# Reading query and key rows back during the projection, a shorter maximum prologue, and the router's normalisations on ScalarE

### Which function is being tuned?

```python
def reference(x, Wq, Wk, Wv, ..., L0_ffn_weight):
    x = x + attention(_layernorm(x), Wq, Wk, Wv)
    x = x + ternary(_layernorm(x), L0_ffn_weight)
    x = x + mixture(_layernorm(x), ...)
    x = x + ternary(_layernorm(x), L0_ffn_weight)
    return x

def attention(x, Wq, Wk, Wv):
    q, k, v = (jnp.einsum('bse,hed->bhsd', x, W) for W in (Wq, Wk, Wv))
    scores = jnp.einsum('bhsd,bhtd->bhst', q, k) / jnp.sqrt(dh)
    scores = jnp.where(causal, scores, -jnp.inf)
    out = jnp.einsum('bhst,bhtd->bhsd', jax.nn.softmax(scores, axis=-1), v)
    return out.transpose(0, 2, 1, 3).reshape(b, s, h * dh)

def mixture(h, ...):
    logits = silu(h @ router_w1.T) @ router_w2.T
    rw, sel = top_k(softmax(logits), 2)
    return sum over the two experts of rw * expert(h)
```

### What was edited?

- The rows of batch 0 for the first head group are read back during the projection, 512 tokens at a time after each of the first four blocks, instead of 2048 tokens at once after the sixth block.
- The maximum rows (`max_rows`) are the first transfers of the attention stage. The rows of the other batch, or of the next head group, are read two transfers at a time between the jobs of the weight expansion, instead of twelve at once.
- The first head group has 11 maximum steps in its prologue instead of 32, and a ramp that paces the remaining ones: 17 by tile 4, 41 by tile 12, 73 by tile 24. From tile 24 on the stream stands where it stood before.
- In the router's stage all normalisations are applied by ScalarE; before, those of blocks 8 to 15 were VectorE's.
- The last ternary layer uses the mixture's buffers `h_hi` and `h_lo` for its normalised operands.

The engines' loops are changed alike for the first head group, so those of ScalarE and VectorE are cut here.

```diff
@@ -108,11 +108,10 @@
         self.high_done_s, self.low_done_s = sem(name + "_n_high"), sem(name + "_n_low")
...
-    def place(self, sb, ps, banks, used=None, per=1, ps_t=None):
+    def place(self, sb, ps, banks, used=None, per=1, ps_t=None, xt=None):
...
         self.used, self.per, self.banks = used, per, banks
-        self.xt_hi = sb("xt_hi", [P, 2, KC, 512], F32R)
-        self.xt_lo = sb("xt_lo", [P, 2, KC, 512], F32R)
+        self.xt_hi, self.xt_lo = xt or [sb(n, [P, 2, KC, 512], F32R) for n in ("xt_hi", "xt_lo")]
         self.ps_t = ps("ps_t", [P, banks, KC, 512]) if ps_t is None else ps_t
@@ -200,13 +199,21 @@
...
-def load_qk(sp, env, qk_parts, b, g):
-
-    for t, (buf, split) in enumerate(((env["q"][b], SPLIT_Q), (env["k"][b], SPLIT_K))):
+def load_qk_rows(sp, env, qk_parts, b, g, n):
+
+    t, r = divmod(n, len(SPLIT_Q))
+    buf, split = ((env["q"][b], SPLIT_Q), (env["k"][b], SPLIT_K))[t]
+    src = qk_parts[t, split[r], g * GRP * DH:(g + 1) * GRP * DH, b * SEQ:(b + 1) * SEQ]
+    sp.dma_start(buf[DH * r:DH * (r + 1)], src.rearrange("(j d) t -> d j t", d=DH)).then_inc(env["qk_loaded"][b], 16)
+
+
+def load_qk_block(sp, env, qk_parts, i):
+
+    for t, (buf, split) in enumerate(((env["q"][0], SPLIT_Q), (env["k"][0], SPLIT_K))):
         for r, p in enumerate(split):
-            src = qk_parts[t, p, bass.ts(g, GRP * DH), b * SEQ:(b + 1) * SEQ]
-            sp.dma_start(buf[DH * r:DH * (r + 1)], src.rearrange("(j d) t -> d j t", d=DH))\
-              .then_inc(env["qk_loaded"][b], 16)
+            src = qk_parts[t, p, 0:GRP * DH, bass.ds(i * 512, 512)]
+            sp.dma_start(buf[DH * r:DH * (r + 1), :, bass.ds(i * 512, 512)], src.rearrange("(j d) t -> d j t", d=DH))\
+              .then_inc(env["qk_loaded"][0], 16)
...
@@ -316,11 +323,10 @@
                         sp.wait_ge(low_done, i * 4 + j + 1 + 4)
                         sp.dma_start(dst.rearrange("a p t -> p a t"), part[:, p, j]).then_inc(stored[p], 16)
-                    if left == SBLK // 2 - 2:
-
-                        for j in range(2):
-                            sp.wait_ge(stored[j], (i + 1) * 32 + 64)
-                        load_qk(sp, env, qk_parts, 0, 0)
+                    if i < SBLK // BATCH:
+
+                        sp.wait_ge(stored[p], (i // 2) * 64 + 64 + 64)
+                        load_qk_block(sp, env, qk_parts, i)
...
@@ -462,7 +468,7 @@
               68: [("moments", 0, 4), ("moments", 0, 5)], 69: [("moments", 0, 6), ("root", 0, 4, 3)],
               72: [("apply", 0, 0)], 74: [("apply", 0, 1)]}
-LEAD = 32
+LEAD, FIRST_LEAD = 32, 11
...
@@ -500,17 +506,17 @@
...
-def attention_prologue():
-
-    return with_lifts(max_stream()[:LEAD])
-
-
-def attention_order(final):
+def attention_prologue(lead):
+
+    return with_lifts(max_stream()[:lead])
+
+
+def attention_order(first, final):
...
     stream = max_stream()
-    stream = with_lifts(stream[LEAD:] + ([] if final else stream[:LEAD]))
+    stream = with_lifts(stream[FIRST_LEAD if first else LEAD:] + ([] if final else stream[:LEAD]))
     tiles = [(b, q, u) for b, q in attention_blocks() for u in range(4 * (q + 1))]
@@ -524,6 +530,13 @@
             target = early + (2 * per_batch - early) * (y - last_block) // (per_batch - last_block)
         target += (x // per_batch) * 2 * per_batch
+        if first:
+            late = LEAD - FIRST_LEAD
+            target += late
+            ramp = ((0, 0), (4, 17), (12, 41), (24, 73))
+            for (x0, m0), (x1, m1) in zip(ramp, ramp[1:]):
+                if x0 <= x < x1:
+                    target = min(target, m0 + (m1 - m0) * (x + 1 - x0) // (x1 - x0))
         mine = []
@@ -578,13 +591,19 @@
         ps_o = ctx.enter_context(nc.psum_tensor("at_ps_o", [P, 512], F32))
...
-        prologue, loop_order, final_order = attention_prologue(), attention_order(False), attention_order(True)
+        prologue, first_prologue = attention_prologue(LEAD), attention_prologue(FIRST_LEAD)
+        first_order, loop_order = attention_order(True, False), attention_order(False, False)
+        final_order = attention_order(False, True)
         kinds = [o[0] for o in loop_order]
...
         pro_lifts = sum(o[0] == "lift" for o in prologue)
         n_slot = sum(k in SLOT_KINDS for k in kinds)
+        first_pro = sum(o[0] in SLOT_KINDS for o in first_prologue)
+        first_lifts = sum(o[0] == "lift" for o in first_prologue)
+        assert first_pro % 2 == 0
+        assert first_pro + sum(o[0] in SLOT_KINDS for o in first_order) == n_pro + n_slot
         assert n_pro % 2 == 0 and n_slot % 2 == 0 and n_score % GRP == 0 and n_value % 2 == 0
@@ -611,28 +630,26 @@
                 for j in range(2):
                     sp.wait_ge(env["stored"][j], (SBLK // 2 + 1) * 64)
-                load_qk(sp, env, qk_parts, 1, 0)
                 for b in range(BATCH):
...
                     load_piece(sp, env, 0, job, win_t, wout_t, taps_t)
...
-                def expert(e, last):
-                    for job in range(JOBS):
-                        sp.wait_ge(env["piece_done"], e * JOBS + job + 2)
-                        store_piece(sp, env, e, job)
-                        if job + 2 < JOBS:
-                            load_piece(sp, env, e, job + 2, win_t, wout_t, taps_t)
-                        elif not last:
-                            load_piece(sp, env, e + 1, job + 2 - JOBS, win_t, wout_t, taps_t)
-
-                for g in range(NGRP - 1):
+                for g in range(NGRP):
                     for b in range(BATCH):
-                        expert(g * BATCH + b, False)
-                        sp.wait_ge(valued, item_end(b, g + 1))
-                        load_qk(sp, env, qk_parts, b, g + 1)
-                for b in range(BATCH):
-                    expert((NGRP - 1) * BATCH + b, b == BATCH - 1)
+                        e, other, group = g * BATCH + b, 1 - b, g + b
+                        for job in range(JOBS):
+                            if group < NGRP and 2 * job < QK_DMAS:
+                                if job == 0 and e:
+
+                                    sp.wait_ge(valued, item_end(other, group))
+                                for n in range(2 * job, 2 * job + 2):
+                                    load_qk_rows(sp, env, qk_parts, other, group, n)
+                            sp.wait_ge(env["piece_done"], e * JOBS + job + 2)
+                            store_piece(sp, env, e, job)
+                            after = e * JOBS + job + 2
+                            if after < EXPERTS * JOBS:
+                                load_piece(sp, env, after // JOBS, after % JOBS, win_t, wout_t, taps_t)
                 for j in range(2):
@@ -663,13 +680,13 @@
                     pool.tensor_tensor(nm3[:, :, 2], nm_r[:], nm3[:, :, 1], ALU.subtract).then_inc(nm_ready, 1)
...
-                for n in range(pro_lifts):
+                for n in range(first_lifts):
                     cut_max(n)
...
                 ins.then_inc(v_copied[0], 1)
...
-                def turn(g, order):
+                def turn(g, order, pro_lifts=pro_lifts):
                     n_lift = v = 0
@@ -679,7 +696,7 @@
                             t, odd = divmod(v % (n_value // BATCH), 2)
-                            if t < KTILES and odd and (order is loop_order or b == 0):
+                            if t < KTILES and odd and (order is not final_order or b == 0):
                                 if t == 0:
...
@@ -704,7 +722,7 @@
                     _, b, q, qt, pair, ch = step
                     if (qt, pair, ch) == (0, 0, 0) and q == 0:
-                        pe.wait_ge(qk_loaded[b], (g + 1 + ahead) * QK_DMAS * 16)
+                        pe.wait_ge(qk_loaded[b], (g + 1 + ahead + (0 if b else SBLK // 2 - 1)) * QK_DMAS * 16)
                     diag = ch == q
...
@@ -738,7 +756,7 @@
                 pe.wait_ge(rows_set, BATCH * 16)
...
-                def turn(g, order):
+                def turn(g, order, n_pro=n_pro, pro_lifts=pro_lifts):
                     s = k = v = n_lift = n_turn = 0
@@ -789,14 +807,15 @@
                         k += kind in SLOT_KINDS
...
-                for g in range(NGRP - 1):
+                turn(0, first_order, first_pro, first_lifts)
+                for g in range(1, NGRP - 1):
                     turn(g, loop_order)
...
             def _(act):
...
-                def turn(g, order):
+                def turn(g, order, n_pro=n_pro):
                     s = n = k = 0
...
@@ -1074,7 +1095,10 @@
                 act.activation(w1_hi[:], w1_raw[:], ACT.Copy).then_inc(w1_hi_done, 1)
                 for n in range(2 * SBLK):
-                    if n + 3 < SBLK:
+                    if n + 3 < 2 * SBLK:
+                        before = n + 3 - SBLK
+                        if before >= XN_SLOTS:
+                            act.wait_ge(xn_stored[(norm.base + n + 3) % XN_SLOTS], before // XN_SLOTS * 16)
                         norm.apply(act, n + 3, True)
@@ -1104,11 +1128,6 @@
```

(15 more changed lines are left out.)

### What does the profiler show before the change?

How to read it: one execution, slowest core, us unless ns; L and a number is a source line. 1 busy time by engine, 2 the same in 40 slices (tenths; PEclk the granted TensorE clock), 3 DMA queues, 4 the chain that set the end, 5 groups by cost and what they waited for, 6 DMA issues and landing times. The chain is left out here.

```text
span 1965.6 us, 32506 instructions
## 1 busy us (share of the span) xinstructions
PE 1805.2 (92%) x11313; PEld 1100.0 (56%) x11313; DVE 1165.3 (59%) x1549; ACT 963.0 (49%) x1867; POOL 1001.1 (51%) x1345
## 2 busy tenths in 40 slices
PE   6959999999999999999998764999999999999996
PEld 5713333333333334333332653888888888888885
DVE  5567778787877878778785666333333333333336
ACT  6605666666656666666667530333333333333335
POOL 4715334354254433534544516666666666666644
PEclk9958999999999999999999875999999999999997
DMA  5694265283644727365331543236335663536433
GB/s 176 166 159 133 70 108 161 96 175 100 107 140 101 185 70 144 117 111 161 103 123 44 200 158 152 69 68 202 70 98 171 201 201 70 182 89 203 95 100 91
DMA packets 115205, 254.15 MB, mean 129 GB/s; under 512 B 16142, under 2 KB 63956, under 8 KB 110932
## 3 DMA queue, kind: packets, MB, share of 16 engines
q1 hardware_dynamic: 88924, 205.50, 37.3%
q0 software_dynamic: 26128, 46.59, 10.2%
HBM read 167.06 MB, written 84.97 MB: 128 GB/s over the span
## 5 line engine op out<-in xcount | busy, mean ns | idle before, releaser
L811 ACT ACTIVATE at_probs<-at_ps_s 128x512 f32<-128x512 f32 (+3 forms) x1280 | 595.1, 536 | 387.1 <-PE at_ps_s L757 199.7
L835 DVE TENSOR_REDUCE at_mx<-at_ps_m 128x2 f32<-128x1024 f32 (+3 forms) x640 | 658.3, 1062 | 158.0 <-PE at_ps_m L713 81.2
L1390 PE MATMUL mx_ps_xz<-w_buf,mx_h_hi 128*128 x1420 | 454.4, 401 | 2.6 <-DVE mx_h_lo L1528 2.6
L713 PE MATMUL at_ps_m<-at_k,at_q 96*128 96x512 bf16 (+3 forms) x1280 | 367.6, 360 | 34.7 <-PEq L294 15.3
L757 PE MATMUL at_ps_s<-at_q,at_k 108*128 108x512 bf16 (+3 forms) x1280 | 368.9, 355 | 22.5 <-DVE at_q L853 11.6
L1347 POOL DMA_INDIRECT mx_got<-xn_d,rows_g x284 | 273.4, 963 | 182.8 <-PE mx_ps_ho L1383 106.7
L775 PE MATMUL at_ps_o<-at_probs,at_v 128*32 128x512 f32 (+3 forms) x2560 | 303.4, 546 | 3.7 <-ACT at_o_t L819 1.1
L757 PEld LDWEIGHTS at_ps_s<-at_q,at_k 108*128 108x128 bf16 x1280 | 107.5, 98 | 347.7 <-ACT at_probs L811 245.4
L1390 PEld LDWEIGHTS mx_ps_xz<-w_buf,mx_h_hi 128*128 128x128 f32 x1420 | 258.4, 189 | 55.7 <-issue 3.2
L1390 PE MATMUL mx_ps_xz<-w_buf,mx_h_lo 128*128 x710 | 282.3, 398 | 0.0
L1547 DVE TENSOR_TENSOR mx_a_lo<-mx_ps_ho,mx_a_hi 128x512 fp32r<-128x512 f32 x71 | 49.2, 693 | 314.6 <-ACT mx_a_hi L1507 314.6
(11 more groups left out here) (206 smaller groups left out, 2401.1 us busy)
## 6 DMA issues: line engine op xcount, KB each, us to landing
wexp<-ex_out SPq DMA_DIRECT2D x96, 512.0 KB, 2.9
w_buf<-wexp SPq DMA_DIRECT2D x32, 1536.0 KB, 12.7
ex_raw<-win_t SPq DMA_DIRECT2D x80, 256.0 KB, 4.7
ex_taps<-taps_t SPq DMA_DIRECT2D x64, 256.0 KB, 4.3
qk_parts<-pj_part SPq DMA_DIRECT2D x32, 384.0 KB, 2.8
at_q<-qk_parts SPq DMA_DIRECT2D x48, 256.0 KB, 9.2
at_k<-qk_parts SPq DMA_DIRECT2D x48, 256.0 KB, 20.2
mx_got<-xn_d,rows_g POOLq DMA_INDIRECT x284, 2.7
```

Source lines behind the costliest of these rows:

```text
L713: ins = pe.matmul(ps_m[:, slot, i, 0:width], qb[b][0:QK_ROWS, h, rows:rows + P], kb[b][0:QK_ROWS, h, ch * 512:ch * 512 + width], start=Tru ...
L811: act.activation(probs[:, unit % 2, h, 0:width], ps_s[:, s % S_BANKS, 0:width], ACT.Exp, scale=SCORE_SCALE).then_inc(exped, 1)
L835: dve.tensor_reduce(mx[:, q % 2, qt, 2 * pair:2 * pair + 2, ch], ps_m[:, slot, :, 0:width], AX.X, ALU.max).then_inc(slot_read, 1)
L1390: ins = pe.matmul(out, a[:, h[0], h[1]], z, start=first and k == 0, stop=last and k == 2)
```

### How fast was the old version?

| what | us |
|---|---|
| median of three runs | 1967.35 (1964.05 to 1967.44) |
| the profiled execution | 1967.82, span 1965.6 |
| TensorE, VectorE, ScalarE, GpSimd busy | 1805.2, 1165.3, 963.0, 1001.1 |
| projection, its last TensorE product | ends near 97 |
| attention, first maximum step to last turn | 113.4 to 1093 |
| ternary layer and router, before the choice of experts | 1094 to 1168 |
| DMA between 130 and 140 us, while rows are read back | 1.04 busy, 119 GB/s |
| DMA between 100 and 110 us, the same | 1.03 busy, 116 GB/s |
| DMA between 70 and 80 us, mostly stores | 0.79 busy, 272 GB/s |

### Faster or slower?

Change in run time: -0.52%.

The changed kernel takes 1954.27 us (median of five runs, 1951.61 to 1957.81) against 1965.1 us for the kernel before in the same comparison. The ratio is 0.9948, 95% interval 0.9932 to 0.9964: 10.8 us faster, where 28 us were forecast. The profiled execution has a span of 1953.3 us against 1965.6 us, 12.3 us less.

The account below looks back on a forecast made before the run. It took VectorE as the limit up to tile 24 and in the router's stage. Attention 26 us (after 2 us for uneven pacing) plus router 4 minus projection 2 gave 28 us, so 1939 us, range 1928 to 1953.

Parts of the forecast that it names:

- tile 24 coming 28 us earlier: Batch 0's last query block, beginning at 226.01 us in the kernel before, was to begin near 198 us.
- becomes the limit; at 93% busy it needs 98 us: From 113.4 us to tile 24 in the kernel before, VectorE's 91 us of work was to set the pace.
- TensorE would allow more: its prologue's 29.47 us ran at a granted clock of 0.50.: Up to tile 24, TensorE was to have room beyond VectorE's pace, its prologue having run at a low clock.
- Maximum steps from 99 us: After the projection, TensorE's first maximum step was to start near 99 us instead of 113.43, no longer behind SyncE's stores.
- the added bytes: In the projection, 0.8 MB of rows a block joining 1.5 MB of stores was to cost 2 us.
- The first score behind the maximum rows: The first score, at 153.54 us behind maximum rows and batch 1's rows, was to lose that wait.
- The router, 4 us: In the router's stage, where VectorE was taken as the limit, moving normalisations to ScalarE was to gain 4 us.
- The three applications in the ternary steps: In the router's stage, three applications of 1.37 us each were to leave VectorE's full stretch.
- the later ones lie where TensorE sets the pace: The router stage's later applications were said to lie where TensorE is the limit; four on ScalarE take 2.07 us.
- The shared buffers of the last normalisation: In the last normalisation, sharing buffers was to cost nothing.
- Later blocks keep their pace.: Query blocks after the start of tile 24 were to run at the same pace as before.
- The strongest way to slower: Small row pieces land slowly, stores back up and the projection stalls 10 us in each of four blocks: 1975 us; slower 0.04.

### Why was the prediction wrong?

The direction was right and the size was not: 28 us were forecast, 10.8 measured. The time, 1954.27 us, lies 1.3 us outside the range (1928 to 1953 us). It would lie further out had a second error not worked the other way: in the traces attention gave 3.5 us where 24 were counted on, and the router's stage 8.0 us where 4 were.

**Main cause.** The gain of starting the scores early was spent before the fourth query block of the first head group. The first score came 35.9 us earlier, and the end of query block 2, 24 tiles later, 5.5 us earlier (224.49 against 230.03 us). Of the 32 maximum steps of the prologue 21 had been moved in among these tiles. With batch 0's rows still read during the projection and the router's part kept, and only the prologue put back to 32 steps, the kernel took 1946.33 us, 8 us less than the whole change (1954.27 us), and that block ended at 214.78 us. A step costs 1.10 us in the prologue (36.83 against 13.70 us with 21 more of them) and 1.55 us among the tiles (106.83 against 74.23 us), so the short prologue is a loss of 9.5 us in the trace. The forecast counted on tile 24 coming 28 us earlier; the early rows without the short prologue brought the end of query block 2 forward by 15.3 us (230.03 to 214.78), and the short prologue took most of that back.

**The step that failed: VectorE "becomes the limit; at 93% busy it needs 98 us" for 91 us of work up to tile 24.** From the first maximum step to tile 24's first score it took 117.35 us, in which VectorE was busy 93.15 us, 79%. The work was sized rightly; the share was not. Before the change the same work had taken 112.6 us (91 of 112.6 us, 81%), and with that share tile 24 would begin at 216.6 us, an estimate from 103.96 us on; it began at 221.31 us, where 198 us had been forecast.

That VectorE would limit was right in part. With its maxima cut to 128 of up to 512 columns, the 24 tiles fell from 106.8 to 90.0 us, and the same cut with 32 steps in the prologue saved only 1.8 of 74.2 us. So 15.1 of the 32.6 us that the moved steps cost the tiles go with VectorE's long maxima. The other 17.5 us stay when these are cut (89.96 against 72.45 us); TensorE's own work on the moved steps is 13.5 us of them (83.97 against 70.51 us busy). The 15.1 us are not VectorE's waits alone, as the cut also raised TensorE's granted clock from 0.88 to 0.94.

What failed was to treat the limit as one engine with its work laid end to end. TensorE works in order through scores, values and maximum steps, with two buffers for the maxima. Where VectorE is late, TensorE stands at a buffer, and the scores behind it wait: its weight loads waited 26 times, 15.5 us in all, for VectorE's maxima in the 24 tiles, and 7 times, 3.3 us, before the change. Where TensorE is in a tile's scores and values, VectorE gets no new products: it waited 11.9 us there for those of the maximum steps. That these alternating waits are why the share stays near 80% is read from the traces; no run changed the number of buffers.

VectorE would not have been made quicker on this operand by a mode. The Trainium skill says in *VectorE: DVE Perf Modes*, section "Why PSUM operands drop a tier", that a PSUM operand in fp32 stays at the basic rate. The trace agrees as far as it goes: single reductions from PSUM take 0.42 us for 256 elements and 1.23 us for 1024, about 1 ns for each further element. No run here tried another type.

**"TensorE would allow more: its prologue's 29.47 us ran at a granted clock of 0.50."** This failed too. Up to the end of query block 2 TensorE was busy 9.87 + 91.16 = 101.0 us, against 29.47 + 73.11 = 102.6 us before: what left the prologue came back among the tiles almost whole. Up to tile 24 it was busy 97.85 us, as much as the whole stretch was forecast to last. The clock did not come back with the shorter prologue. In the changed kernel it stood at 0.50 for all of the prologue (103.96 to 117.66 us) and to about 127 us, and fell to it again near 141, 175 and 222 us, each time where TensorE had had many pauses (it was busy 5.2 of the 9 us from 133 to 142 us) and waited for the next block's maximum rows. The Trainium skill says in *TensorE: Matmul & The Clock Gate*, section "What's actually happening", that there are only these two levels, 1.2 and 2.4 GHz, and that activity releases the upper one; the rows agree. A mean of 0.88 over the 24 tiles means about 26 us at the lower level; even if TensorE had worked through all of them, the upper level would have saved at most 13 us of the 32.6 (an estimate). So the low clock is a part of the loss and not the main one, and two runs fit this: with the moved steps paced six steps further ahead the clock stayed at 1.00 in query blocks 1 and 2, these took 5.6 us less and block 0 4.1 us more, and the end of block 2 moved by 1.5 us; with unused products that filled some of TensorE's pauses in the prologue it moved by 3.1 us. No run kept the clock up throughout, so its own price stays open.

**Maximum steps from 99 us.** They were forecast to start there and start at 103.96 us. The queue of stores, which had held the next stage back to 113.4 us, was gone, as forecast. But the row pieces delayed the stores in the projection: SyncE waited until 74.29 us for one block's stores to land, issued twelve loads until 81.22 us, and only then the next block's stores. ScalarE waited for stores twice, 3.99 and 6.29 us, and the projection ended 3.5 us later (VectorE copies the last values at 99.64 instead of 96.17 us), where 2 us had been forecast for the added bytes. The trace puts this down to the order on the queue more than to the bytes: the DMA share was 0.54 from 70 to 80 us and went to 1.02 only from 82 to 88 us, when those stores were landing. With those 2 us the forecast came to 101 us; the rest is the end of the stage itself, VectorE's ternary weights, which were done at 100.0 us before, hidden behind the store queue, and are done at 103.5 us now.

**The first score behind the maximum rows.** Right: from the first maximum step to the first score it took 13.7 us with 11 steps, with no wait for a transfer. The wait had been short, though: with 32 steps put back the prologue took 36.8 us against 40.1 us, 3.3 us less.

**The router, 4 us.** Its stage shrank by 8.0 us in the trace (72.0 to 64.1 us), and with this part alone by 8.6 us, which the timed runs gave as 4.5 us (interval 1.2 to 7.9), so the size of this gain stays open. The three applications in the ternary steps brought 2.0 us up to the router's first activation, half of what was forecast for them (39.8 to 37.8 us from the stage's first application). The step that missed more is "the later ones lie where TensorE sets the pace": in that stretch TensorE waited three times, 3.2 us in all, for tiles that VectorE applied, its clock was 0.74, and with ScalarE applying them it kept 1.00. The other 5.9 us of the trace lie behind that activation.

**The shared buffers of the last normalisation** cost nothing that the trace shows; everything behind the router's stage differs by 0.8 us.

**"Later blocks keep their pace."** Not quite: the lead of 5.5 us at the end of query block 2 grew to 7.0 and was 3.5 us at the end of attention. It shrank in three query blocks of the third head group, which took 38.5 to 45.8 us at a granted clock of 0.94 to 0.97, where they had taken 37.2 to 44.7 us at 0.99 to 1.00. With the prologue put back to 32 steps the lead shrank in the same blocks. Whether the change brings this about or the execution does is not shown.

**The strongest way to slower**, stores held up by 10 us in each of four blocks, did not happen; ScalarE's two waits came to 10.3 us and the whole delay to 3.5 us.

### What carries over to other kernels?

Work that is taken out of a prologue and put into a loop is free only if every engine that it uses has room there, in the very tiles where it comes due: price one step in both places before counting the earlier start as a gain. Where two engines hand buffers to each other in order, do not divide the sum of the busier one's work by a high share; take the share that the same pair reaches in the trace at hand (VectorE's was 81% before the change, 79% with it, and 83% with 32 steps put back). And add up the other engine's work over the same stretch, at the clock that it had, before calling it free. And when a wait is removed, ask what ended just behind it, since that will be the next one.

### What did the runs show of the hardware?

TensorE's clock came up and fell again within one short prologue: with some of its pauses filled by unused products it was at 1.00 from 108 to 114 us and at 0.50 from 114 to 120 us, after it had been busy for 1.31 of the 3 us from 111 to 114 us. Loads of rows into 16 partitions, 256 KB each, moved only 116 GB/s at a DMA share of 1.03, while traffic that was mostly stores from 128 partitions moved 272 GB/s at 0.79. Cut to 64 KB each, twelve loads kept SyncE issuing for 5.5 to 6.9 us, and the next block's stores on the same queue went out behind them.
